# A fused convolution and mixture-of-experts block: routing weights repeated over channels by DMA, layer 1 in two bursts

### Which function is being tuned?

```python
# x: (32, 64, 56, 56) f32; ln_c, ln_t normalize over the 64 channels
def conv_block(x, gamma, beta_bn, W, b):           # batch norm, then a 3x3 convolution of signs
    xn = (x - mu) * rsqrt(var + 1e-4) * gamma + beta_bn    # mu, var of each channel, over all images
    m = mean(abs(xn), axis=channel)
    alpha = sum(abs(W), axis=(1, 2, 3)) / 576
    y = conv(sign(xn), sign(W), 1) + b
    return relu(y * conv(m, full((3, 3), 1 / 9), 1) * alpha)

def moe(tokens, router_w, w1, b1, w2, b2):         # 8 experts, the best 2 count
    probs = softmax(tokens @ router_w.T)
    rw, re = top_k(probs, 2)
    combine = zeros((N, 8)).at[rows, re].set(rw / rw.sum(-1))
    out = tokens
    for e in range(8):
        h = gelu(tokens @ w1[e] + b1[e])
        out = out + combine[:, e:e + 1] * (h @ w2[e] + b2[e])
    return out

x = x + conv_block(ln_c(x), ...)
t = tokens_of(x)                                   # (pixels, 64)
return images_of(t + moe(ln_t(t), ...))
```

### Which lines change?

Four things change in the second pass. (1) The routing weights of a chunk are no longer repeated over channels by matmuls. Instead, one more matmul in `sums` adds up their three bf16 parts into 16 rows of float32 (8 experts x 2 images), beside the sums that are there; `stat` grows to 128 rows, these 16 rows go to a scratch tensor in DRAM, and two DMAs read them back with each row repeated over 64 partitions into `cbc`, which is double-buffered by chunk. The pipeline gets a stage for it (FETCH), and `ct` keeps seven chunks. (2) GELU writes its result over its input in PSUM, and the product reads it from there; `hid` is gone, the four banks `z` hold two pairs of experts. (3) GELU and product each handle both images in one instruction of 128 x 896. (4) Layer 1 is issued in two bursts, pairs 0 and 1 at the start of a turn, 2 and 3 later, and the other steps of all engines are put in another order; layer 2 of pairs 2 and 3 comes in the next turn.

```diff
@@ -60,14 +60,14 @@
 QUAD = 32
 NQ = 4
 STAT = 3 * QUAD
-Q_LOG, Q_VAR, Q_MAG = 0, 1, 2
+Q_LOG, Q_VAR, Q_MAG, Q_ROW = 0, 1, 2, 3
 NEWTON = 12
 NRA, NRB = 8, 11
 
 
 SIGN = 22
 MAG = SIGN - 1
-BPART = 11
+BPART = 12
 CONV = BPART - 1
 CENT = CONV - 1
 VAR = CENT - 1
...
@@ -78,6 +78,7 @@
 ROUTE = LOGIT - 1
 WEIGH = ROUTE - 1
 COMB = WEIGH - 1
+FETCH = COMB - 1
 DONE = -1
 BOX_SLOT = (NCH - 1 - (MAG - 1)) % NCH + 1
 BOX_AHEAD = (MAG - 1 + BOX_SLOT - 1) // NCH
...
@@ -102,13 +103,12 @@
         col = t[:, None] % W - t[None, :] % W
         box[:, d + 1] = ((abs(row) <= 1) & (abs(col) <= 1)) / np.float32(TAPS)
 
-    spread = np.zeros((KP, EP * 128), np.float32)
+    row_sum = np.zeros((KP, QUAD), np.float32)
     pick = np.zeros((KP, 2, 2, C), np.float32)
     for i in range(2):
         for part in range(3):
             for e in range(NE):
-                o = (e // 2) * 128 + (e % 2) * C
-                spread[i * C + part * NE + e, o:o + C] = 1
+                row_sum[i * C + part * NE + e, (e % 2) * NE + (e // 2) * 2 + i] = 1
             pick[i * C + R_ROW + part, 0, i] = 1
             pick[i * C + B_ROW + part, 1, i] = 1
     p1_pick = np.zeros((P1_ROWS, NQ, 2, C), np.float32)
...
@@ -179,6 +179,7 @@
 def metaformer_block(nc, x, gamma, beta_bn, conv_w, conv_b, router_w, w1, b1, w2, b2, consts, out):
     x_d = x.rearrange("(p i) c h w -> p (i c) (h w)", i=2)
     out_d = out.rearrange("(p i) c h w -> p (i c) (h w)", i=2)
+    c_d = nc.dram_tensor("c_scratch", [2, 2 * NE, CH], F32, kind="Internal").ap()
     v_d = nc.dram_tensor("v_scratch", [NP, 128, PIX], F32, kind="Internal").ap()
 
     with ExitStack() as ctx:
...
@@ -224,13 +225,13 @@
         yr = sb("yr", [128, 2, CH])
         xc2 = sb("xc2", [128, NCH, CH])
         u = sb("u", [128, NCH, CH])
-        hid = sb("hid", [128, 4, CH])
-        hs = sb("hs", [128, 4, CH])
+        hs = sb("hs", [128, EP, 2, CH])
+        cbc = sb("cbc", [128, 2, EP, 2, CH])
         ob = sb("ob", [128, 2, CH])
         p_stat = yr
-        staged = hs[:, :, :].rearrange("p a n -> p (a n)")
+        staged = hs[:, :, :, :].rearrange("p m i n -> p (m i n)")
         cw = staged[:, 0:C * TAPS]
-        stat = sb("stat", [STAT, CH])
+        stat = sb("stat", [128, CH])
         pvar = sb("pvar", [TP, 2 * NT * NQ])
         prt = sb("prt", [TP, 2, NTP * 2])
         var = sb("var", [TP, NT * 2])
...
@@ -255,28 +256,30 @@
         top = sb("top", [TP, 2, 6, NT * 2])
         M1, K1, GAP, TH, K2, C2 = range(6)
         cs = sb("cs", [TP, 2, NT * 2, C], BF16)
-        ct = sb("ct", [KP, 2, CH], BF16)
-
-        bank = [ctx.enter_context(nc.psum_tensor(f"bank{i}", [128, 512], F32)) for i in range(8)]
-        z_b, cb_b, acc_b, y_b, bc_b, misc_b = bank[0:2], bank[2:4], bank[4], bank[5], bank[6], bank[7]
-        R_PICK, B_PICK = EP * 128, EP * 128 + 2 * C
-        spread_f = hid[0:KP, 0:2, :].rearrange("p a n -> p (a n)")[:, 0:EP * 128 + 2 * 128]
-        p1_pick_f = hid[0:P1_ROWS, 2:4, :].rearrange("p a n -> p (a n)")[:, 0:NQ * 128]
+        ct = sb("ct", [KP, NCH, CH], BF16)
+
+        z = ctx.enter_context(nc.psum_tensor("z", [128, 4, 512], F32))
+        bank = [z[:, i, :] for i in range(4)]
+        bank += [ctx.enter_context(nc.psum_tensor(f"bank{i}", [128, 512], F32)) for i in range(4, 8)]
+        acc_b, y_b, bc_b, misc_b = bank[4], bank[5], bank[6], bank[7]
+        R_PICK, B_PICK = QUAD, QUAD + 2 * C
+        spread_f = staged[0:KP, 1024:1024 + QUAD + 2 * 128]
+        p1_pick_f = staged[0:P1_ROWS, 2048:2048 + NQ * 128]
 
         def bank_of(n, usual, while_filling):
             return while_filling if filling(n) else usual
 
         def c2_bank(n):
-            return bank_of(n, y_b, z_b[0])
+            return bank_of(n, y_b, bank[0])
 
         def sums_bank(n):
-            return bank_of(n, y_b, z_b[1])
+            return bank_of(n, y_b, bank[1])
 
         def rstd_bank(n):
             return bank_of(n, bc_b, acc_b)
 
         def parts_bank(n):
-            return bank_of(n, misc_b, cb_b[0])
+            return bank_of(n, misc_b, bank[2])
 
         misc_bf = misc_b[:, :].bitcast(BF16)
         x2_b = xs[:, 0, :, :, :].rearrange("p i r c -> p (i r c)").bitcast(F32)[:, 0:PIX]
...
@@ -315,7 +318,9 @@
         tanh_done, route_b, parts_ready = sem("tanh_done"), sem("route_b"), sem("parts_ready")
         route_a = [sem(f"route_a{n}") for n in range(NRA)]
         ct_ps, ct_done = sem("ct_ps"), sem("ct_done")
-        z_ps, h_done, cb_ps, s_done, l2_done = (sem(s) for s in ("z_ps", "h_done", "cb_ps", "s_done", "l2_done"))
+        z_ps, h_done, s_done, l2_done = (sem(s) for s in ("z_ps", "h_done", "s_done", "l2_done"))
+        c_put = [sem(f"c_put{b}") for b in range(2)]
+        c_got = [sem(f"c_got{b}") for b in range(2)]
         out_done = sem("out_done")
         waited = sem("waited")
 
...
@@ -365,6 +370,10 @@
 
             n = 7 * tau.n + j
             return n, not peeled(n) or -first <= n < TOTAL - last
+
+        def turn_of(p, k):
+
+            return (p.r + k) % 2, 7 * p.h + (7 * p.r + k) // 2
 
         def x_tile(p):
 
...
@@ -446,11 +455,13 @@
 
             def step(tau):
                 for j in range(NCH):
+                    on(tau, j, FETCH, put_rows)
+                    on(tau, j, FETCH, get_rows)
                     p = tau + 2
-                    if j == 1 and p.live():
+                    if j == 0 and p.live():
                         wait(sp, x1_done, 7 * (p.n - 1) + HA)
                         load(xin, x_d, p, HA * CH, x_a)
-                    if j == 4 and p.live():
+                    if j == 3 and p.live():
                         wait(sp, x1_done, 7 * (p.n - 1) + NCH)
                         load(xin, x_d, p, HA * CH, x_b)
                     p = tau + 3
...
@@ -477,6 +488,27 @@
                     for half, row in ((rows, ROWS * k + 1), (other, ROWS * k)):
                         sp.dma_start(xs[half, p.r, i, row:row + ROWS, :], sg[rows, b, :, :]).then_inc(shifted[b], 16)
 
+            def put_rows(p, k):
+                g = 7 * p.n + k
+                b, nth = turn_of(p, k)
+                sp.wait_ge(stat_done, g - COMB + MAG + 1)
+                passed(sp)
+                wait(sp, c_got[b], 32 * nth)
+                passed(sp)
+                sp.dma_start(c_d[b], stat[Q_ROW * QUAD:Q_ROW * QUAD + 2 * NE, :]).then_inc(c_put[b], 16)
+
+            def get_rows(p, k):
+                g = 7 * p.n + k
+                b, nth = turn_of(p, k)
+                sp.wait_ge(c_put[b], 16 * nth + 16)
+                passed(sp)
+                wait(sp, s_done, 4 * (g - 1))
+                passed(sp)
+                rows_of = c_d[b].rearrange("(e r) n -> e (r n)", e=2)
+                for e2 in range(2):
+                    sp.dma_start(cbc[e2 * C:(e2 + 1) * C, b, :, :, :].rearrange("p m i n -> p (m i n)"),
+                                 rows_of[e2:e2 + 1, :].broadcast_to([C, 2 * EP * CH])).then_inc(c_got[b], 16)
+
             load(vt, v_d, Pair(0, 0), VA * CH, v_a)
             load(vt, v_d, Pair(0, 0), VA * CH, v_b)
             steps(sp, step)
...
@@ -593,6 +625,7 @@
                         wait(pe, y_done, upto(n + CONV + 1))
                     wait(pe, stat_done, n + MAG)
                 (p, k), (q, kk), (l, kl) = ahead(tau, j, MAG), ahead(tau, j, VAR), ahead(tau, j, LOGIT)
+                c, kc = ahead(tau, j, COMB)
                 mm = None
                 if p.live():
                     pe.wait_ge(s_abs, 7 * p.n + k + 1)
...
@@ -602,6 +635,9 @@
                 if l.live():
                     pe.wait_ge(u_done, 7 * l.n + kl + 1)
                     mm = pixel_sums(dst, Q_LOG, u[:, kl, :], router)
+                if c.live():
+                    pe.wait_ge(ct_done, n + BPART + 1)
+                    mm = pixel_sums(dst, Q_ROW, ct[:, kc, :], spread[:, 0:QUAD])
                 mm.then_inc(sums_ps, 1)
 
             def turn_sums(tau, j):
...
@@ -655,20 +691,20 @@
                 n = g - CONV
                 pe.wait_ge(ct_done, parts_upto(n))
                 if not filling(n):
-                    wait(pe, u_done, n + NORM)
+                    wait(pe, u_done, upto(n + NORM + 1))
                 if peeled(g):
                     wait(pe, q_done, g)
-                to_channels(bc_b, B_PICK, ct[:, (p.r + k + CONV) % 2, :]).then_inc(beta_ps, 1)
+                to_channels(bc_b, B_PICK, ct[:, (k - BPART + COMB) % NCH, :]).then_inc(beta_ps, 1)
 
             def spread_rstd(p, k):
                 g = 7 * p.n + k
                 n = g - NORM
                 pe.wait_ge(ct_done, parts_upto(n))
                 if not filling(n):
-                    pe.wait_ge(q_done, upto(n + CONV + 1))
+                    pe.wait_ge(q_done, upto(n + CONV))
                 if peeled(g):
                     wait(pe, u_done, g)
-                to_channels(rstd_bank(n), R_PICK, ct[:, (p.r + k + NORM) % 2, :]).then_inc(rb_ps, 1)
```

(185 more changed lines are left out.)

### What did one profiled run look like?

The page is one execution under the profiler, slowest core; times in us unless marked ns, Lnnn a source line. Parts: engine busy times, 40 slices in busy tenths (PEclk is TensorE's granted clock), DMA queues, the critical chain, the costliest instruction groups (busy, mean ns, idle before and its releaser), DMA issues.

```text
span 1752.6 us, 44184 instructions
## 1 busy us (share of the span) xinstructions
PE 1665.3 (95%) x10257; PEld 640.2 (37%) x10257; DVE 1375.5 (78%) x4983; ACT 1140.8 (65%) x2111; POOL 687.9 (39%) x2180
## 2 busy tenths in 40 slices
PE   6999949799999999999999999999999999999998
PEld 2333313233333333333333333333333333333332
DVE  3888842788888887888878887888788888888886
ACT  4666636567676766666767666767666667656554
POOL 2444402644444443444434443444344444444310
PEclk8999957899999999999999999999999999999999
DMA  5888645322222222122222222222222221110000
GB/s 161 250 257 256 228 150 164 92 91 60 89 60 79 70 70 78 55 85 66 82 66 81 70 81 67 81 71 81 67 82 69 81 71 59 39 43 17 22 23 27
DMA packets 98724, 159.56 MB, mean 91 GB/s; under 512 B 17808, under 2 KB 89984, under 8 KB 98464
## 3 DMA queue, kind: packets, MB, share of 16 engines
q1 hardware_dynamic: 97440, 155.83, 28.6%
q10 hardware_dynamic: 1024, 0.85, 0.2%
HBM read 78.64 MB, written 51.38 MB: 74 GB/s over the span
## 4 chain that ended last, share of the span: by engine, by line
PE 78%; issue 8%; POOL 5%; DVE 5%; ACT 2%; SPq 1%; POOLq 1%; DVEq 0%; DMA 0%; ACTq 0%
PE bank L718 23%; PE bank L743 19%; PE bank L648 7%; PE bank L491 7%; PE bank L729 5%; PE bank L685 5%; PE bank L506 4%; PE bank L498 4%; PE bank L740 2%; POOL rtz L1343 1%; POOL rtz L1344 1%; PE bank L704 1%; POOL rtz L1342 1%; POOL prt L1345 1%; ACT hid L904 1%
## 5 line engine op out<-in xcount | busy, mean ns | idle before, releaser
L1180 DVE TENSOR_TENSOR hs<-bank,hid 128x448 f32<-128x448 f32 x896 | 552.6, 618 | 205.6 <-ACT hid L904 203.0
L904 ACT ACTIVATE hid<-bank,b1s 128x448 f32<-128x448 f32 x896 | 519.5, 631 | 280.1 <-PE bank L718 279.9
L718 PE MATMUL bank<-u,w1s 64*128 64x448 f32 x1792 | 459.0, 589 | 9.5 <-issue 5.0
L743 PE MATMUL bank<-hs,w2s 128*64 128x448 f32 x1792 | 426.6, 552 | 0.8 <-DVE hs L1180 0.8
L1342 POOL TENSOR_TENSOR rtz<-rt 112x8 f32<-112x8 f32 x336 | 67.8, 202 | 424.7 <-DVE rt L1161 406.6
L718 PEld LDWEIGHTS bank<-u,w1s 64*128 64x128 f32 x1792 | 135.1, 185 | 222.0 <-ACT hid L904 161.1
L1398 POOL TENSOR_TENSOR x1t<-x1t,u 128x448 f32<-128x448 f32 x112 | 133.6, 1193 | 174.2 <-DVE u L1170 174.2
L743 PEld LDWEIGHTS bank<-hs,w2s 128*64 128x64 f32 x1792 | 112.3, 136 | 154.6 <-issue 126.5
L729 PE MATMUL bank<-ct,spread 64*128 64x448 bf16 x896 | 160.1, 350 | 7.2 <-DVE hs L1180 6.2
L860 ACT ACTIVATE yr<-bank,par 128x448 f32<-128x448 f32 x112 | 81.1, 724 | 115.5 <-PE bank L648 115.4
L491 PE MATMUL bank<-vt,img_mean 128*32 128x448 f32 x448 | 146.2, 579 | 6.6 <-ACT vt L853 5.1
(11 more groups left out here) (131 smaller groups left out, 2597.7 us busy)
## 6 DMA issues: line engine op xcount, KB each, us to landing
xs<-sg SPq DMA_DIRECT2D x448, 58.0 KB, 2.0
v_scratch<-x1t SPq DMA_DIRECT2D x112, 224.0 KB, 2.9
out_dram<-ob SPq DMA_DIRECT2D x112, 224.0 KB, 2.0
vt<-v_scratch SPq DMA_DIRECT2D x16, 896.0 KB, 5.6
xin<-in_x_dram SPq DMA_DIRECT2D x16, 896.0 KB, 4.7
xin<-in_x_dram SPq DMA_DIRECT2D x56, 224.0 KB, 3.7
xs<-in_x_dram SPq DMA_DIRECT2D x56, 224.0 KB, 3.4
vt<-v_scratch SPq DMA_DIRECT2D x16, 672.0 KB, 4.4
```

Of the source, the lines that this page charges most:

```text
L718: pe.matmul(z_b[i][:, :CH], w1s[rows, m * 128:(m + 1) * 128], u[rows, k, :], start=True, stop=True).then_inc(z_ps, 1)
L743: mm = pe.matmul(rows[i], w2s[:, m, :], hs[:, 2 * (m % 2) + i, :], start=False, stop=(m == EP - 1))
L904: nc.scalar.activation(hid[:, 2 * (m % 2) + i, :], z_b[i][:, :CH], ACT.Gelu, bias=b1s[:, m:m + 1]).then_inc(h_done, 1)
L1180: nc.vector.tensor_tensor(hs[:, h, :], cb_b[i][:, :CH], hid[:, h, :], ALU.mult).then_inc(s_done, 1)
```

### How long did it take before?

| | |
|---|---|
| time, median of 3 runs | 1751.74 us (1751.25 to 1752.19) |
| profiled execution | 1754.4 us, its span 1752.6 us |
| TensorE matmul busy | 1665.3 us (95%), 10257 instructions |
| TensorE weight load busy | 640.2 us (37%) |
| VectorE busy | 1375.5 us (78%), 4983 instructions |
| ScalarE busy | 1140.8 us (65%), 2111 instructions |
| GpSimd busy | 687.9 us (39%), 2180 instructions |
| chain that ended last | PE 78%, issue 8%, POOL 5%, DVE 5%, ACT 2% |
| granted TensorE clock, mean | 0.975 |
| DMA | 159.56 MB, mean 91 GB/s |

### What did the forecast say?

TensorE's instruction stream, busy 12.47 of 12.71 us a chunk, was taken as the bound. Savings of 0.7 to 1.4 us a chunk, taken as 1.0, times about 110 chunks gave 110 us less: 1642 us, range 1580 to 1745.

### What happened to the run time?

The edit cost 10.8% of the run time.

The changed kernel takes 1940.47 us (median, 1937.43 to 1946.65) against 1751.49 us, a ratio of 1.1084 with a 95% interval of 1.1056 to 1.1112: 10.8% slower. The profiled execution took 1941.18 us, its span is 1939.4 us.

A forecast was written before the change was run, and what follows sets the result against it.

The forecast's parts named there:

- The fixed part of an instruction: In merged VectorE product and ScalarE GELU instructions: paying it less often saves 0.6 and 0.3 us a chunk.
- The lead: From the small store's issue to the product: about one period plus 2 us, near 14 us, available for store and repeat.
- The other side named in the prediction: In the DMA path: repeated reads or queueing behind image loads make the product wait every chunk; 1890 us, slower 0.18.

### Why was the prediction wrong?

The prediction was 1642 us (1580 to 1745), faster with a chance of 0.78. The kernel takes 1940 us, 10.8% more than before.

The main cause: the repeated weights come by a chain of two dependent DMAs, a 28-KB store of 16 rows and a 1.835-MB load that repeats them (the repeat), and the store lands only behind the previous repeat. The next repeat is issued after that, so repeats never overlap: 11.3 us until one has landed and 2.9 us until the next is issued make the turn of 14.2 us (the time for one chunk; 12.7 before). VectorE's product, and with it layer 1 and TensorE, waits for them (280.6 us of VectorE's idle time). With everything kept but the repeat's wait for the store, the kernel took 1665 us (ratio to before 0.951, interval 0.949 to 0.953) instead of 1940, with the same bytes and the same 1.46 ms of DMA work, at a DMA share of 0.96 instead of 0.79. With the wait kept but half the bytes it took 1628 us: it takes both, the wait and the large repeat.

Point by point:

- "TensorE's instruction stream bounds the stage, and its removed matmuls and the new order save about 1.0 us a turn, 110 us." The size was good for the sum, partly by luck, not for its parts. With a quarter of the repeat, so that the repeat is off the path, a turn fell from 12.71 to 11.50 us and the kernel to 1632 us (ratio 0.932, interval 0.930 to 0.933). But the weight matmuls, priced at 0.8 to 1.4 us a turn, are worth only 47 us, 0.42 us a turn, when they alone are left out of the kernel before (1704 us). As work their price was right: TensorE's busy time falls by 95.0 us, 0.85 us a chunk. In the old order about half of that turns into waiting, most of it for VectorE: the matmuls that spread values over channels wait 35.5 us for it from 340 to 1600 us, and 3.6 before. The rest comes from bursts and merged instructions together; the two were not separated.
- "The product falls to 1.09 us, GELU to 1.08." Measured 1086 and 980 ns. The fixed part of an instruction, for which the prediction names no rows, was right for VectorE and a little too small for ScalarE.
- "1.835 MB cost 5.8 us of the 16 DMA engines, share 0.7, no bound." Mis-sized: the repeat's packets take 8.5 us of 16 engines, and the steps between three sizes of it give 9.0 us, 203 GB/s with all engines busy, where the other traffic's 67 GB/s at a share of 0.21 had suggested 319. With 128 separate rows instead of repeated ones the DMA work was the same (1460 against 1453 us), so it is not the repetition. With the rest of a turn's traffic, a turn holds 11.2 us of DMA work (0.79 x 14.17; without the dependence 0.96 x 11.75 = 11.3). That is a floor next to TensorE's 11.5, where the prediction saw none.
- "Store 2.9 us, repeat 8 to 10 us, together 11 to 13; about 14 us are there, so it fits." This is the step that failed. The store's 2.9 us were read from a store that was not queued behind a large load. Here it took 7.0 us (1.6 us with half the bytes, where it was issued after the previous repeat had landed), and the repeat 11.2 us until both its DMAs had landed: 18.6 us from the store's issue (medians). The lead was read rightly: with a quarter of the repeat about 14.4 us pass from the store's issue to the product. But comparing the sum with that lead assumes that chunks overlap in the DMA queues. They do not: the next repeat is issued after the store has landed, and the store lands after the previous repeat, so a repeat and the gap behind it are the turn itself. A queue of its own for the store did not free it: 6.3 us to landing, 1839 us (ratio 1.050, interval 1.049 to 1.052).
- The other side named in the prediction, "queueing stretches store and fetch to 16 us, the period becomes 14, 1890 us", is what happened (18.6 us, 14.17 us, 1940 us). The chance of 0.18 for slower was too low, for the queueing could be read off the program: each store is issued while the previous repeat, eight times the bytes of the output's store, is under way.
- Not in the prediction: the clock. When the product waits long enough, TensorE falls idle, and the granted clock fell from 1.00 to 0.50 (2.4 to 1.2 GHz) behind it. Over the stage it is 0.94 against 1.00 before, and 0.99 without the dependence. That TensorE is slowed in this way is a consequence of the waits: the same 9469 matmul instructions were busy for 1630.3 us here and 1541.0 us without the dependence. How much of the 14.17 us this makes was not measured by itself. The Trainium skill, "TensorE: Matmul & The Clock Gate", section "What's actually happening", says that activity is what releases the throttle; the trace agrees, with 0.50 right behind a stretch without a matmul.

### What carries over to other kernels?

Price a DMA path that feeds every turn as a loop, not only as a latency against a lead: write down what is in flight when each transfer is issued, and what its completion waits for. A small store that gates the next large load should be issued ahead of the previous large load, a turn earlier, or not be on that path at all; here only the second was measured, with the wait taken out (1665 us), and not an earlier issue. Take the cost of bytes from transfers of the same shape; moving 1.8 MB a turn to save matmuls worth 0.42 us brought the DMA engines to a share of 0.96, right at the bound, even with the wait taken out.

### What did the hardware show?

- Large repeats, each two DMAs into 64 partitions, ran at 203 GB/s (steps between three sizes) to 217 GB/s (their own packets) at full occupation of the 16 DMA engines, for repeated and for separate rows of 14336 bytes alike, where the other traffic's 67 GB/s took a share of 0.21. Packets of 14336 bytes into 64 partitions took 1.12 us, packets of 7168 bytes into 128 partitions 0.28 us. Whether the 64 partitions are the cause was not tested.
- A 28-KB store issued about 5 us before a 1.8-MB load had landed took 7.0 us on the same queue and 6.3 us on another, and in none of 2 x 111 turns did it land before that load. Issued 2.8 us after a load of half the size had landed, it took 1.6 us.
- GELU that reads and writes PSUM over two banks took 980 ns for 128 x 896, against 2 x 631 ns for the halves into SBUF.
